# Centring the third front by a matrix, and scaling its rows only where they leave PSUM

**Profiler page.** How to read it: one execution, slowest core, us unless ns; L and a number is a source line. 1 busy time by engine, 2 the same in 40 slices (tenths; PEclk the granted TensorE clock), 3 DMA queues, 4 the chain that set the end, 5 groups by cost and what they waited for, 6 DMA issues and landing times. The chain is left out here.

```text
span 1180.7 us, 16332 instructions
## 1 busy us (share of the span) xinstructions
PE 1068.3 (90%) x5930; PEld 906.6 (77%) x5930; DVE 720.8 (61%) x1502; ACT 536.8 (45%) x1050; POOL 354.7 (30%) x309
## 2 busy tenths in 40 slices
PE   6897799999999999999999979989996956888885
PEld 5676678878878878878888867878785446888885
DVE  6635663573573473573573565372554679999994
ACT  4275433343343343343342434232343545778776
POOL 2100100130130140140130040030370936888995
PEclk9999899999999999999999999999999968999998
DMA  8010000010010010010020010010100610000002
GB/s 270 1 36 1 19 1 1 18 36 0 18 36 0 2 51 0 0 53 0 0 69 20 0 54 18 1 37 19 39 16 25 223 37 1 2 19 18 19 19 72
DMA packets 34700, 36.91 MB, mean 31 GB/s; under 512 B 1325, under 2 KB 29018, under 8 KB 34650
## 3 DMA queue, kind: packets, MB, share of 16 engines
q1 hardware_dynamic: 34528, 36.25, 9.7%
q10 hardware_dynamic: 90, 0.02, 0.0%
q0 software_dynamic: 32, 0.00, 0.0%
HBM read 27.88 MB, written 8.39 MB: 31 GB/s over the span
## 5 line engine op out<-in xcount | busy, mean ns | idle before, releaser
L801 ACT ACTIVATE gate<-PS,cols 128x256 f32<-128x256 f32 (+2 forms) x312 | 155.6, 565 | 201.7 <-PE PS L94 190.3
L1879 POOL TENSOR_TENSOR VT<-VT,PENT 128x1024 f32<-128x1024 f32 x61 | 129.6, 2156 | 11.1 <-DVE VT L2029 11.1
L92 PE MATMUL PS<-XSh,WIh 128*128 128x256 f32 (+2 forms) x312 | 116.5, 373 | 16.9 <-DVE XSl L850 7.5
L2286 PE MATMUL PS<-wh,VT 128*128 128x129 f32 x1024 | 123.8, 280 | 7.5 <-DVE xr L2044 6.1
L860 DVE TENSOR_TENSOR IG<-gate 128x256 f32<-128x256 f32 (+2 forms) x48 | 24.0, 499 | 171.7 <-ACT gate L801 171.7
L2286 PEld LDWEIGHTS PS<-wh,VT 128*128 128x128 f32 x1024 | 120.5, 197 | 8.6 <-issue 6.9
L92 PE MATMUL PS<-ATh,N0h 128*128 128x512 f32 x320 | 127.1, 397 | 0.0
L597 POOL TENSOR_SCALAR VE<-MV 128x8 f32<-128x8 f32 x16 | 6.9, 432 | 396.1 <-DVE MV L539 396.1
L93 PE MATMUL PS<-ATl,N0h 128*128 128x512 f32 x320 | 125.1, 391 | 0.0
L94 PE MATMUL PS<-ATh,N0l 128*128 128x512 f32 x320 | 125.0, 391 | 0.0
L92 PE MATMUL PS<-ATh,N1h 128*128 128x512 f32 x256 | 105.7, 413 | 2.1 <-DVE N1l L887 1.7
(11 more groups left out here) (264 smaller groups left out, 2385.7 us busy)
## 6 DMA issues: line engine op xcount, KB each, us to landing
NAT<-in_adj_dram SPq DMA_DIRECT2D x8, 512.0 KB, 7.4
XL<-in_x_dram SPq DMA_DIRECT2D x8, 512.0 KB, 4.4
x_dram<-Z SPq DMA_DIRECT2D x8, 512.0 KB, 3.0
XA<-x_dram SPq DMA_DIRECT2D x8, 512.0 KB, 4.3
XN<-in_x_dram SPq DMA_DIRECT2D x7, 512.0 KB, 3.7
out_dram<-xo SPq DMA_DIRECT2D x7, 512.0 KB, 3.2
XL<-x_dram SPq DMA_DIRECT2D x4, 512.0 KB, 4.2
Z<-x_dram SPq DMA_DIRECT2D x4, 512.0 KB, 3.9
```

Of the source, the lines that this page charges most:

```text
L92: nc.tensor.matmul(out_ap, lh, rh, start=start, stop=False, skip_group_check=True)
L801: nc.scalar.activation(gates[g][:, 0:n], PS[:, g, 0:n], ACT.Tanh if g == GATE_G else ACT.Sigmoid, bias=col(C_LSTM + 4 * (p - 1) + g)).then ...
L1879: nc.gpsimd.tensor_tensor(V[j], V[j], PENT[:, j, :], ALU.add).then_inc(m_ok.sem, 1)
L2286: mm = nc.tensor.matmul(att(t), V[j][:, t * P:(t + 1) * P], WH[b % NW][:, j, :], start=(j == 0 and t % 3 == 0), stop=(j == NT - 1), skip_g ...
```

**Timings so far.**

| | before |
|---|---|
| time, median of 3 | 1183.95 us |
| the profiled execution's own time | 1182.49 us |
| its span | 1180.7 us |
| busy over the span: PE, VectorE, ScalarE, GpSimd | 1068.3, 720.8, 536.8, 354.7 us |
| from 960 us on (221 us): PE, VectorE, ScalarE, GpSimd | 177.69, 198.73, 159.74, 174.74 us |

**Reference program.**

```python
x = _layernorm(x + _L2_gnn_ref(x, adj, ...), axis=-1)      # (8, 1024, 128)
# _L3_gnn_ref(h=x):
Wh = jnp.einsum('bnf,fo->bno', h, W)
s1 = Wh @ a1
s2 = Wh @ a2
e = s1[:, :, None] + s2[:, None, :]
e = jnp.where(e >= 0, e, ALPHA * e)
e = jnp.where(adj_matrix[None] == 0, -jnp.inf, e)
attention = jax.nn.softmax(e, axis=-1)
h_prime = jnp.einsum('bij,bjo->bio', attention, Wh)
x = _layernorm(x + h_prime, axis=-1)
# _layernorm: (x - mean) / sqrt(var + 1e-05)
```

**Patch.** The rows in XA are centred and never scaled. Where the block was transposed on TensorE, it is multiplied by a matrix CM (the identity less 1/128 everywhere), which transposes and takes each row's mean away. The row statistics on VectorE (`bn_stats`, `bn_aggr`) and `front_scale` on ScalarE and VectorE are gone; ScalarE squares each row and adds it up (`front_squares`), GpSimd makes the reciprocal norm RS3 from it in two instructions instead of four, and the transposes of the rows no longer wait for it. RS3 is multiplied in at three places: into s1 and s2 on VectorE (`row_terms`, once a batch), into the eight tiles of the product that ScalarE takes out of PSUM (eight instructions in place of two), and into the softmax sums on VectorE (`SUMR`, once a batch). The lists of all engines are ordered anew.

```diff
+                def front_squares(b, h):
+                    y_ok.reach(act, b, h + 1)
+                    fsq.reach(act, b if h else b - 1, 1 if h else 2)
                     for t in range(4 * h, 4 * h + 4):
-                        ins = nc.scalar.activation(XA[:, b, t, :], XA[:, b, t, :], ACT.Identity,
-                                                   bias=SH3[:, b % 2, t:t + 1], scale=RS3[:, b % 2, t:t + 1])
-                    ins.then_inc(x3_ok.sem, 1 if b else 2)
+                        ins = nc.scalar.activation(SQJ[:, t % 4, :], XA[:, b, t, :], ACT.Square, scale=1.0 / math.sqrt(D),
+                                                   accum_out=MS3[:, b, t:t + 1])
+                    ins.then_inc(fsq.sem, 1)
...
                 def features_taken(b):
+                    wh_pe.reach(act, b)
+                    fpow.reach(act, b, 2)
+                    att_pe.reach(act, b - NW)
                     for b0, b1, n in PARTS:
                         t0, t1 = 3 * b0, 3 * b0 + n * (b1 - b0)
                         o = PS[:, PS2 + b0:PS2 + b1, 0:n * (D + 2)].rearrange("p b (n d) -> p b n d", d=D + 2)
-                        nc.scalar.activation(WH[b % NW][:, t0:t1, 0:D].rearrange("p (b n) d -> p b n d", b=b1 - b0),
-                                             o[:, :, :, 0:D], ACT.Copy).then_inc(wh_ok.sem, 1)
+                        for t in range(t0, t1):
+                            ins = nc.scalar.activation(WH[b % NW][:, t, 0:D], o[:, (t - t0) // n, (t - t0) % n, 0:D], ACT.Copy, scale=RS3[:, b, t:t + 1])
+                        ins.then_inc(wh_ok.sem, 1)
...
                 def front_power(b):
...
-                    nc.gpsimd.tensor_scalar(ve, var, LN_EPS, None, ALU.add).then_inc(fpow.sem, 1)
-                    nc.gpsimd.tensor_scalar(sh, mean, -1.0, None, ALU.mult).then_inc(fpow.sem, 1)
-                    fpow.reach(pool, b, 2)
-                    nc.gpsimd.tensor_tensor(rs, ve, neg_half[:, :], ALU.pow).then_inc(fpow.sem, 1)
-                    fpow.reach(pool, b, 3)
-                    nc.gpsimd.tensor_tensor(sh, sh, rs, ALU.mult).then_inc(fshift.sem, 1)
+                    ve = VE3[:, b, :]
+                    fsq.reach(pool, b)
+                    nc.gpsimd.tensor_scalar(ve, MS3[:, b, :], LN_EPS, None, ALU.add).then_inc(fpow.sem, 1)
+                    fpow.reach(pool, b, 1)
+                    nc.gpsimd.tensor_tensor(RS3[:, b, :], ve, neg_half[:, :], ALU.pow).then_inc(fpow.sem, 1)
...
+                def row_terms(b):
+                    wh_ok.reach(dve, b, 2)
+                    fpow.reach(dve, b, 2)
+                    d_pe.reach(dve, b - 2)
+                    s2_pe.reach(dve, b - 2)
+                    small.reach(dve, b - 2, 6)
+                    nc.vector.tensor_tensor(S12[:, b % 2, :, :], SRAW[:, b % 2, :, :],
+                                            RS3[:, b, :].rearrange("p (t s) -> p t s", s=1).broadcast_to([P, NT, 2]), ALU.mult).then_inc(s_ok.sem, 1)
...
-                def front_stats(b):
-                    y_ok.reach(dve, b)
-                    fshift.reach(dve, b - 2)
-                    for t in range(NT):
-                        ins = nc.vector.bn_stats(ST3[:, b % 2, t, :], XA[:, b, t, :])
-                    ins.then_inc(fst.sem, 1)
-                    fst.reach(dve, b)
-                    for t in range(NT):
-                        ins = nc.vector.bn_aggr(MV3[:, b % 2, t, :], ST3[:, b % 2, t, :])
-                    ins.then_inc(fvar.sem, 1)
...
                 def totals(b):
...
+                    nc.vector.tensor_tensor(SUMR[:, b % 2, :], SUM[:, b % 2, :], RS3[:, b, :], ALU.mult).then_inc(sumr_ok.sem, 1)
...
-                    transposes(FRONT_BANKS[b][h], [Z3[b % 2][:, columns(t)] for t in part(h)]).then_inc(zt_pe.sem, 1)
+                    for t in part(h):
+                        mm = nc.tensor.matmul(PS[:, FRONT_BANKS[b][h], columns(t % 4)], Z3[b % 2][:, columns(t)], CM[:, :],
+                                              start=True, stop=True, skip_group_check=True)
+                    mm.then_inc(zt_pe.sem, 1)
...
                 def forth(b, h, free=None):
-                    if (b, h) == (0, 1):
-                        pe.wait_ge(x3_dve, 1)
-                    else:
-                        x3_ok.reach(pe, b, h + 1)
+                    y_ok.reach(pe, b, h + 1)
...
# order of VectorE's list at its head, before
-                front_stats(0)
...
-                front_stats(1)
...
-                front_scale(0, 1)
-                added(3, 0)
-                added(3, 1)
                 features(0, 1)
-                front_stats(2)
-                front_stats(3)
+                row_terms(0)
                 maximum(0, 0)
```

More of the change, by code:

```diff
@@ L1539, in program @@
         SUM, SUM2 = (sb(l3, n, [P, 2, NT]) for n in ("SUM", "SUM2"))
-        ST3 = sb(l3, "ST3", [P, 2, NT, 6])
-        MV3 = sb(l3, "MV3", [P, 2, NT, 2])
-        VE3, RS3, SH3 = (sb(l3, n, [P, 2, NT]) for n in ("VE3", "RS3", "SH3"))
+        SRAW = sb(l3, "SRAW", [P, 2, NT, 2])
+        CM = sb(l3, "CM", [P, P])
+        SQJ = sb(l3, "SQJ", [P, 4, D], BF16)
+        MS3, VE3, RS3 = (sb(l3, n, [P, B, NT]) for n in ("MS3", "VE3", "RS3"))
+        SUMR = sb(l3, "SUMR", [P, 2, NT])
         OV3, OVE3, ORS3 = (sb(l3, n, [P, 2, NT]) for n in ("OV3", "OVE3", "ORS3"))
@@ L1552, in program @@
         z_ok, zt_pe, y_ok = Count("z_ok", 1), Count("zt_pe", 2), Count("y3", 2)
-        fst, fvar, fpow, fshift = (Count(f"front_{n}", k) for n, k in (("stats", 1), ("var", 1), ("pow", 3), ("shift", 1)))
+        fsq, fpow = Count("front_squares", 2), Count("front_pow", 2)
+        sumr_ok = Count("sumr_ok", 1)
         ovar, opow, oscale = (Count(f"out_{n}", 1) for n in ("var", "pow", "scale"))
-        x3_ok, x3t_pe, f_ok = Count("x3_ok", 2), Count("x3t_pe", 2), Count("f3_ok", 2)
-        wh_pe, wh_ok = Count("wh_pe", 1), Count("wh_ok", 4)
+        x3t_pe, f_ok = Count("x3t_pe", 2), Count("f3_ok", 2)
+        wh_pe, wh_ok, s_ok = Count("wh_pe", 1), Count("wh_ok", 4), Count("s_ok", 1)
         s2_pe, d_pe, d_ok = Count("s2_pe", 1), Count("d_pe", 2), Count("d_ok", 2)
@@ L1561, in program @@
         res_ok = Count("res_ok", 2)
-        ones_ok, x3_dve, f_dve, m_dve = (sem(n) for n in ("ones_ok", "x3_dve", "f3_dve", "m_dve"))
+        cm_ok, f_dve, m_dve = (sem(n) for n in ("cm_ok", "f3_dve", "m_dve"))
         z_first, res_dve = sem("z_first"), sem("res_dve")
@@ L1615, in features, with node_terms @@
                     nc.scalar.activation(F3[b % 2][:, halves[h]], PS[:, FRONT_BANKS[b][h], :], ACT.Copy).then_inc(f_ok.sem, 1 if b else 2)
-                def row_terms(b):
+                def node_terms(b):
                     wh_pe.reach(act, b)
[L1619 to L1622, removed]
+                    s_ok.reach(act, b - 2)
                     for b0, b1, n in PARTS:
@@ L1696, in _ @@
                 slopes(1, 1)
+                front_squares(2, 1)
+                features(2, 0)
+                exponential(0, 0)
+                front_squares(3, 0)
+                features(2, 1)
+                exponential(0, 1)
+                normal(4)
+                front_squares(3, 1)
                 normal(5)
-                exponential(0, 0)
-                exponential(0, 1)
-                features(2, 1)
+                front_squares(4, 0)
                 exponential(0, 2)
-                front_scale(3, 0)
-                taken(2)
                 exponential(0, 3)
-                normal(6)
+                node_terms(2)
+                features_taken(2)
+                front_squares(4, 1)
+                slopes(2, 0)
                 exponential(0, 4)
@@ L1708, in _ @@
                 exponential(0, 6)
-                slopes(2, 0)
-                front_scale(3, 1)
-                slopes(2, 1)
[L1712 to L1716, removed]
-                features(4, 0)
[L1718 to L1722, removed]
+                exponential(0, 7)
@@ L1723, in _ @@
+                features(3, 0)
+                exponential(1, 0)
+                normal(6)
+                features(3, 1)
+                front_squares(5, 0)
+                exponential(1, 1)
+                node_terms(3)
+                features_taken(3)
+                slopes(2, 1)
+                features(4, 0)
                 exponential(1, 2)
                 exponential(1, 3)
-                normal(7)
-                exponential(1, 4)
-                row_squares(0)
-                exponential(1, 5)
@@ L1729, in _ @@
[L1729 to L1733, removed]
+                exponential(1, 4)
+                features(4, 1)
+                squares(0)
+                front_squares(5, 1)
+                exponential(1, 5)
+                row_squares(0)
+                slopes(3, 0)
+                exponential(1, 6)
+                exponential(1, 7)
+                front_squares(6, 0)
@@ L1734, in _ @@
+                normal(7)
+                node_terms(4)
+                features_taken(4)
```

(257 more changed lines are left out.)

132 lines of the change are left out of this document (54 added, 78 removed).

**Forecast.** The prediction took the last block's chain to run through VectorE until about 1095 us, then mostly TensorE's sums to 1168 us. Gains of 6 us from the head and about 5 us behind it, 11 us, gave 1173 us, range 1166 to 1182.

**After the run.** The kernel now needs 0.6% more time.

The changed kernel takes 1191.86 us (median of 6 runs, 1189.81 to 1194.04), the kernel before, measured beside it, 1184.47 us. The ratio is 1.006 with a 95% interval of 1.0046 to 1.0073: 7.4 us slower. The forecast was 1173 us. The profiled execution took 1189.81 us, its span is 1188.0 us.

What follows compares the result with a forecast made beforehand.

Steps and rivals of the forecast that it cites:

- The forecast priced the two multiplications: Last block, VectorE: two small multiplications a batch come back at 0.2 us each with their waits, 3 us in all.
- about 15 us lighter: Last block: net VectorE work after statistics and scaling leave and two small multiplications a batch come back; not all 15 us arrive.
- The statistics, 17.6 us, and the scaling: Last block, VectorE: statistics of eight batches with their waits, 17.6 us, all on the chain, and about 1 us of scaling go.
- the head: Last block up to the first score at 985.00 us: four statistics and the transposes' wait for GpSimd go, some 6 us earlier.
- the 5 us behind the head: After the first score: about 5 us gained beyond the head's 6 us, with the late part gaining some gaps between masks.
- the late part: Late stretches, GpSimd busy 19.67 of 20 us: follows its masks, gains the earlier start and part of the gaps between masks.
- The forecast's way to a slower kernel: ScalarE's longer list delays exponentials and PSUM release; 2 us a batch beyond the gain, ending near 1189 us; chance of slower 0.13.
- about 10 us was forecast: Last block, ScalarE: squares and the product in eight pieces add about 10 us in all, mostly hidden.

**Why the prediction was wrong.**

**The main cause.** The change puts two small multiplications a batch on VectorE, each of two SBUF tensors, and such an instruction waits until the mask that GpSimd is working on ends (a mask is one GpSimd instruction of 128x1024 elements and 2.15 us). The 16 of them took 13.5 us in place of 2.6 us. With each replaced by an instruction of the same size that reads one SBUF tensor and leaves the factor out, in unchanged lists, the kernel took 1180.22 us instead of 1191.86 us. With the complete computation kept, the row terms scaled by ScalarE and the softmax sums multiplied on their way out of PSUM, it took 1181.18 us, 0.36% faster than the kernel before. So the second SBUF input turned a gain of 4 us into a loss of 7 us. Adding such multiplications to the kernel before cost it 12.8 us with two inputs and 3.7 us with one.

**The step that failed.** The forecast priced the two multiplications at 0.2 us each with their waits, 3 us in all, and VectorE at about 15 us lighter. They took 0.93 and 0.76 us each. VectorE's busy time fell by 5 us, from 720.8 to 715.6 us; in the complete kernel without the second inputs it fell by 16 us, to 704.7 us. The price of 0.2 us was right for the instruction alone (0.16 us with one input); it was taken by size, and GpSimd's part in it was not asked for, although the forecast itself had GpSimd busy 19.67 of 20 us with masks, which makes the meeting of the two likely. Nine of the 16 met a mask.

**Right: what was removed.** The statistics, 17.6 us, and the scaling left VectorE, and the statistics lay on its chain. Without the second inputs part of that came through: 1180.22 us is 4.3 us under the kernel before.

**Right: the head.** The first score was expected some 6 us earlier and came 5.5 us earlier (979.44 us after 984.92 us), or 6.7 us when it is counted from the start of the stage. Behind it VectorE had gaps: 21.64 us busy of the 25 us from 980 to 1005 us, against 24.96 us before, while the chain went through squares, the copy of the features, the centring on TensorE and back. With one input the head is as gappy (19.82 us busy of these 25).

**Too high: the 5 us behind the head.** The forecast added 6 us from the head and 5 us behind it, 11 us. When the main cause is taken away the gain is 4.3 us, 1180 us in place of 1173 us, so the sum remains too high by 7 us. The profiled runs, counted from the start of the stage, show where: with one input the first score comes 6.9 us earlier than in the kernel before and the last batch is finished 5.6 us earlier, so nothing was added behind the head. Whether this goes back to the gaps of VectorE just named, and whether the squares themselves or their place in the list cause them, was not tried.

**Not settled: what limits the late part.** The forecast let the late part follow GpSimd's masks, with part of the gaps between masks as a gain. With one input the last four batches took 18.2 to 19.6 us each, after 18.0 to 18.9 us before, so there was no gain. That GpSimd sets this pace is not shown. It was busy 57.63 of the 60 us from 1100 to 1160 us with one input (58.58 us before, 52.94 us in the change), but TensorE was busy 54.59 us of them, and the chain of waits ran through its sums for most of that stretch. In the change GpSimd's masks waited for late scores, in gaps of up to 3.48 us.

**Not the cause: ScalarE and the order of the lists.** The forecast's way to a slower kernel was ScalarE holding back exponentials and buffers. The exponentials waited less than before for masks (9.2 us after 12.7 us), ScalarE's busy time rose by 5 us where about 10 us was forecast, and 48 further small ScalarE instructions left the kernel at 1181.18 us. The order of the lists was a gain: the changed arithmetic in the old order took 1211.52 us with two inputs and 1193.41 us with one, 20 and 13 us more than in its own. The outcome on the slower side thus came by a way that the forecast did not name.

**What to carry to other kernels.**

Before a small VectorE instruction is put beside a GpSimd that is busy with large operations like these masks, count its SBUF inputs: with two, its price was up to a whole mask here (2.05 us for 8 elements), and with one in PSUM its own 0.16 us. Here it paid to multiply a factor in where the data leaves PSUM anyway, on VectorE or as ScalarE's scale. In the profile look for a wide spread of one tiny instruction's duration, and lay its ends beside the other engine's: the wait counts as busy time here, and the lists of idle time and its causes do not show it.

**What the runs showed that was not expected.**

The duration of the multiplications is set by the rest of the running mask: from 161 to 2050 ns for the same 16 elements. Beside GpSimd's power of 128x8 elements, which also has two SBUF inputs and takes 1.67 us, a multiplication took 0.17 us. The waiting VectorE is shown as busy (19.93 us of 20 from 1120 to 1140 us, with some 4 us of waiting among it), so a full engine in the table of stretches need not be working.

The same wait can cost more than its own length. In the changed kernel in the old lists, 12.5 us of waits on VectorE (15.1 us busy less 2.6 us) cost 18.1 us. In the change's own lists 10.9 us cost 11.6 us, and in the kernel before 7.5 us cost about 9 us, which is the same within the noise.

TensorE's clock fell in some runs in the late part, and the same work then took longer: 64 matmuls of the sums took 7.38 us in the kernel before and in the run with one input, 9.96 us in the change, where TensorE had been idle for 2.92 us and its granted clock was 0.50 (1.2 GHz) from 1140 to 1144 us, and 9.02 us in the complete kernel without the second inputs, after 1.05 us of idle time at 0.61 from 1132 to 1136 us. So the clock also falls without the waits of the small multiplications, and what it is worth in the times was not tried.
